# Cross attention: the maximum is subtracted on the vector engine, three tiles ahead, instead of on GpSimd

### Which function is being tuned?

```python
kvx = jnp.einsum('bsi,oi->bso', cond, w_kv_x)
kx, vx = jnp.split(kvx, 2, axis=-1)
kx = _ln(kx.reshape(b, sc, g, d), kxln_w, kxln_b)
vx = vx.reshape(b, sc, g, d)
xout = _gqa(qx, kx, vx).reshape(b, s, nh * d)
...
def _gqa(q, k, v):
    scale = 1.0 / np.sqrt(q.shape[-1])
    scores = jnp.einsum('bsghd,btgd->bghst', q, k) * scale
    p = jax.nn.softmax(scores, axis=-1)
    return jnp.einsum('bghst,btgd->bsghd', p, v)
```

### Which lines change?

GpSimd no longer subtracts Mb from the scores. VectorE does, with the same operation on the same tiles: three tiles before its loop over tiles, and in the loop tile t + 3 before the work on tile t. The semaphore that ScalarE's exponential waits for is now raised by VectorE. GpSimd goes straight to the low parts of the last two context chunks, in the last sequence as well.

```diff
+        AHEAD = 3
...
-                pool.wait_ge(S["m_spread"], 2 * b + 1)
-                for t in range(TT):
-                    pool.tensor_tensor(Sx[:, t, :], Sx[:, t, :], Mb[0:TP, :], ALU.subtract)\
-                        .then_inc(S["m_shifted"], 1)
-                    if t == TT - 3 and not has_next:
-                        low_ctxn(b, 2)
-                if has_next:
-                    low_ctxn(b, 2)
+                low_ctxn(b, 2)
                 low_ctxn(b, 3)
...
+            def shift_scores(b, t):
+                if t == 0:
+                    dve.wait_ge(S["m_spread"], 2 * b + 1)
+                dve.tensor_tensor(Sx[:, t, :], Sx[:, t, :], Mb[0:TP, :], ALU.subtract)\
+                   .then_inc(S["m_shifted"], 1)
+
...
                 if has_next:
                     key_sums(b + 1, 2)
                     key_sums(b + 1, 3)
+                for t in range(AHEAD):
+                    shift_scores(b, t)
                 for t in range(TT):
+                    if t + AHEAD < TT:
+                        shift_scores(b, t + AHEAD)
                     if has_next and 4 + t < TT:
                         key_sums(b + 1, 4 + t)
```

### Where does the old version spend its time?

One profiled execution on the slowest core, in us unless ns is written; L12 is line 12 of the kernel. 1 busy time (PEld: TensorE's weight loads), 2 busy tenths in 40 slices (PEclk: granted clock), 3 DMA queues, 4 the chain that ended last, 5 costly groups with the idle time before them and its releaser, 6 DMA issues. The chain is left out here.

```text
span 1686.0 us, 17773 instructions
## 1 busy us (share of the span) xinstructions
PE 1395.7 (83%) x6346; PEld 1056.5 (63%) x6346; DVE 1187.2 (70%) x1414; ACT 647.5 (38%) x1002; POOL 495.6 (29%) x207
## 2 busy tenths in 40 slices
PE   7415998899999899899898998998957788676778
PEld 3312545578788688697796886886856754343345
DVE  6976665667877968968878779779679366443443
ACT  2114555433543443534524434534333413231211
POOL 1930000212723614525327127136165200010000
PEclk9657889899999999999999998998988889787889
DMA  6000002021011010010010110100220311325510
GB/s 242 1 0 0 22 23 84 23 109 37 9 48 29 10 56 18 18 56 9 28 56 9 40 35 9 47 27 9 78 94 19 140 48 44 119 74 161 159 44 11
DMA packets 23263, 86.28 MB, mean 51 GB/s; under 512 B 1912, under 2 KB 2024, under 8 KB 21240
## 3 DMA queue, kind: packets, MB, share of 16 engines
q1 hardware_dynamic: 23216, 85.66, 15.4%
HBM read 79.69 MB, written 5.96 MB: 51 GB/s over the span
## 5 line engine op out<-in xcount | busy, mean ns | idle before, releaser
L618 POOL TENSOR_TENSOR Sx<-Sx,Mb 125x896 f32<-125x896 f32 x96 | 256.2, 2704 | 40.5 <-ACT Mb L879 40.5
L1216 PE MATMUL PS<-Ph,ctxn_high 125*128 125x448 f32 x384 | 155.1, 404 | 72.8 <-DVE Pl L1866 65.9
L784 ACT ACTIVATE sqx<-PS 125x512 f32<-125x512 f32 x192 | 107.9, 596 | 222.1 <-DVE kss L1827 136.0
L1866 DVE TENSOR_TENSOR Pl<-Sx,Ph 125x896 fp32r<-125x896 f32 x96 | 169.8, 1769 | 13.4 <-ACT Ph L801 10.3
L595 POOL TENSOR_TENSOR ctxn_low<-ctxn_raw,ctxn_high 125x768 fp32r<-125x768 f32 x32 | 70.2, 2195 | 340.4 <-ACT ctxn_high L777 340.4
L1216 PE MATMUL PS<-wkh,ctxT_high 128*125 128x512 f32 x384 | 155.7, 406 | 3.8 <-ACT sqx L784 2.6
L1827 DVE TENSOR_REDUCE kss<-sqx 125x4 f32<-125x512 f32 x192 | 122.6, 680 | 44.9 <-ACT sqx L784 40.2
L1217 PE MATMUL PS<-wkl,ctxT_high 128*125 128x512 f32 x384 | 153.6, 400 | 0.0
L1218 PE MATMUL PS<-wkh,ctxT_low 128*125 128x512 f32 x384 | 153.2, 399 | 0.0
L1218 PE MATMUL PS<-Ph,ctxn_low 125*128 125x448 f32 x384 | 148.9, 388 | 0.0
L1217 PE MATMUL PS<-Pl,ctxn_high 125*128 125x448 f32 x384 | 148.8, 388 | 0.0
(11 more groups left out here) (310 smaller groups left out, 2720.9 us busy)
## 6 DMA issues: line engine op xcount, KB each, us to landing
ctxT_raw<-in_ctxT SPq DMA_DIRECT2D x32, 375.0 KB, 3.0
ctxn_raw<-in_ctxn SPq DMA_DIRECT2D x32, 375.0 KB
e_ctxT<-in_ctxT SPq DMA_DIRECT2D x8, 1500.0 KB, 23.0
e_ctxn<-in_ctxn SPq DMA_DIRECT2D x8, 1500.0 KB
wproj_raw<-in_wproj SPq DMA_DIRECT2D x2, 2048.0 KB, 11.3
qx_d<-qxTi SPq DMA_DIRECT2D x4, 896.0 KB, 3.8
qxb<-qx_d SPq DMA_DIRECT2D x8, 448.0 KB, 6.5
wx_q<-in_wx_q SPq DMA_DIRECT2D x1, 2048.0 KB, 12.6
```

The source lines that it names most:

```text
L618: pool.tensor_tensor(Sx[:, t, :], Sx[:, t, :], Mb[0:TP, :], ALU.subtract)\
L784: act.activation(sqx[:, k, :], PS[0:TP, 2 * (t % 2) + k, :], ACT.Square)\
L1216: pe.matmul(out, high, rhs_high, start=start, stop=False)
L1866: dve.tensor_tensor(Pl[:, t, :], Sx[:, t, :], Ph[:, t % PRING, :].bitcast(F32), ALU.subtract)\
```

### How long did it take before?

| | before |
|---|---|
| time, median of 3 runs | 1688.89 us (1686.23 to 1691.06) |
| span of the profiled execution (its time, first to last instruction) | 1686.0 us |
| TensorE matmul (PE) busy | 1395.7 us, 83% |
| TensorE weight load (PEld) busy | 1056.5 us, 63% |
| VectorE (DVE) busy | 1187.2 us, 70% |
| ScalarE (ACT) busy | 647.5 us, 38% |
| GpSimd (POOL) busy | 495.6 us, 29% |
| mean granted TensorE clock | 0.907 of full speed |

### What was expected?

TensorE sets the pace but waits for VectorE's Pl, slowed by GpSimd's subtractions. Seven sequences at 8 us give 56 us, the last about 5, together 61 us off: 1628 us, range 1606 to 1658.

### Did it help?

Run time went down by 2.7%.

The changed kernel takes 1641.26 us (median of 4 runs, 1640.33 to 1645.03) beside 1688.75 us before (median of 4): a ratio of 0.973, 95% interval 0.9709 to 0.9751, 47.5 us less. The forecast was 1628 us, with 1606 to 1658 as its range.

The account below looks back on a forecast made before the run.

Parts of the forecast that it names:

- Cause of the gain: Exponential phase: GpSimd's subtractions on the same scores slow VectorE; removal saves 1.8 us a tile on Pl, some 0.5 on the sum.
- the rival that the exponentials were merely waiting for GpSimd's slow pace: Exponential phase, set up with the experiments: overlap cost little; giving GpSimd subtractions nobody awaits leaves 1636 to 1650 us.
- First three tiles: Tiles 0 to 3 of a sequence: vector tile 5.2 to 5.7 us, so tile 3's product begins 8.5 us earlier.
- The three subtractions ahead of the loop: Sequence start: they cost 3.3 us, offset by about 2 us idle and 1.8 off Pl; first product begins about when it did.
- what is lost again behind tile 3: Behind tile 3: a little is lost where the vector tile is longer than TensorE's, leaving 8 us a sequence.
- The other side: VectorE's queue: subtractions delay first Pl and key sums 1 to 2 us a sequence beyond the gain; about 1700 us; slower 0.04.

### Why the forecast had the direction and the mechanism, and 13 us too much gain

**Cause of the gain: confirmed.** The main cause of the 47.5 us is that GpSimd's subtractions held VectorE up while both worked on SBUF operands. In the sequence read closely, the fourth, with GpSimd subtracting, VectorE's Pl (the low part of a tile's exponentials, without which TensorE can't make the tile's product) took 2.85 to 2.90 us four times (1.09 without), three rounding steps 3.00, 2.53 and 2.31 us (1.08, 0.62 and 0.39), the running sum 1.60 to 1.62 (1.08): some 15 us of VectorE's time, more than the 13.7 us that twelve subtractions now cost it. When twelve subtractions of the same shape were given back to GpSimd on data that nobody reads, the changed kernel went from 1641.3 to 1771.9 us. That run also answers the rival that the exponentials were merely waiting for GpSimd's slow pace: nobody waited for those twelve, and they cost 18.7 us a sequence. In the kernel before VectorE waited for the exponential itself only once, 6.1 us in the last sequence, which has no key work to fill the time; there the rival has a part. And the forecast spoke of GpSimd working on the same scores; those twelve worked on other data in SBUF, and the hold-up was the same.

A second, smaller part was not forecast: over the whole phase VectorE waited 10.3 us for Ph, the rounded high part of the exponentials, before the change and 0.3 after it.

The Trainium skill says in "SBUF — State Buffer", section "Who interferes with whom", that a VectorE instruction with two SBUF inputs contends with a GpSimd instruction that reads SBUF, that cast, copy and tensor-scalar can, and that a reduction does not. The traces agree: tensor-tensor on two SBUF tiles 1.09 us alone and up to 2.9 beside GpSimd, a tensor-scalar 0.62 and 2.5, key sums 1.27 us for two in either case. The same page of the Trainium skill also has it, in section "SBUF: two separate sides", that one engine waits for the other's whole instruction instead of sharing bandwidth; the eight-column subtraction that took 1.81 us beside GpSimd and 0.16 alone bears that out.

**First three tiles: right, a little better than forecast.** The forecast put tile 3's product 8.5 us earlier; against tile 0's product it came 9.1 us earlier, at 5.3 us a tile (forecast 5.2 to 5.7). The three subtractions ahead of the loop did not delay the first Pl, as was argued: it ended 9.6 us after VectorE had filled the diagonals by which the maximum is spread, before 10.3.

**The step that was mis-sized: what is lost again behind tile 3.** The forecast took TensorE for the pace from tile 3 on, so that of 8.5 us about 0.5 would be lost. Six of 10.7 us were lost in the sequence shown: from Pl of tile 3 to Pl of tile 11 VectorE needed 26.8 us before and 32.8 us after. TensorE's 5.3 us a tile holds only up to tile 5, because the keys of the next sequence run out there; behind it TensorE has one product a tile (2.6 us for that of tile 5), and VectorE is the pace again. After the change TensorE's last wait in this sequence is 0.88 us for Pl of tile 9, and from there it runs the last three products without a wait. Five of the twelve subtractions lie behind Pl of tile 3, and they take 1.0, 1.0, 2.7, 1.0 and 1.0 us from start to start, 6.7 us in all. The long one met a context low part that GpSimd makes at that moment; before the change the sum of tile 6 met it (1.55 instead of 1.08 us). Cutting the last three subtractions to 8 of 896 columns alone took 20.7 us off the changed kernel; if TensorE had been the pace there, it would have taken nothing off.

So the sum for one sequence is that of VectorE's queue over the whole phase, not over its first tiles. In the sequence shown the change took away about 17.9 us (7.2 on Pl, 5.7 on rounding, 2.4 on the sum and its first copy, 0.5 more on the sum of tile 6, 2.1 of time that it stood idle ahead of the first Pl) and put in 13.7 us for twelve subtractions: 4.2 us, where 4.7 were measured. The six middle sequences, the second to the seventh, gained 6.2 us on the mean, the first 3.4 and the last, which has no keys to make, 10.4; the forecast had 8 for each of the first seven and 5 for the last. That the last gained twice its forecast, for no reason that was given, hid some of the miss.

**The other side.** A delay of the first Pl or of the key sums by more than the hold-up gives back did not come: every sequence gained. The subtractions do cost, though: with nearly all of their columns left out the changed kernel took 1597.5 us, so 43.8 us of the time after hang on their place on VectorE.

The kernel before ended its six middle sequences between 62.3 and 65.2 us after the diagonals, while the one after is at 57.6 in each. The four longest are those in which VectorE waited 1.0, 1.0, 3.4 and 3.7 us for Ph of tile 10. ScalarE makes it behind a context chunk whose transfer it waited for, 1.5 to 2.7 us in each of the six, and it began that Ph 59.6 to 61.0 us after the diagonals in these four and at 57.9 and 58.4 in the other two; after the change it waited for no such transfer. What stays open is why the transfers came at different times, and the 3.2 us by which the profiled execution after entered the phase later, since no changed instruction of the phase lies ahead of it.

### What carries over to other kernels?

Before work is moved from GpSimd to VectorE, add up what GpSimd's operation costs VectorE while both run: here, in the sequence read closely, 13.7 us of added work displaced 17.9 us of hold-up and waiting. Then take the added work over the whole phase up to its last hand-over, not up to the first tile at which the other engine keeps up: a phase whose key work runs out half-way changes its pace-setter there. A gain read at one tile is a gain only if it is still there at the last one.

### What did the runs show of the hardware?

A very small VectorE instruction can cost more than a large one does alone: a subtraction of 125x8 took 1.81 us behind a GpSimd instruction, and one of 125x896 1.09 us with GpSimd idle. Making the instruction small did not take it out of GpSimd's way.

At tile 6 the late Pl cost TensorE more than the wait. Windows of the kernel after, around the 3.41 us that TensorE stood at tile 6 (stretch, length, then busy us and count by engine, granted clock, DMA share, GB/s):

```profile
790.00:804.00 14.00, 14.00 (x66) 11.89 (x64) 13.86 (x15) 7.67 (x11) 2.56 (x1) 1.00 0.07 25
804.00:807.60 3.60, 0.21 (x2) 0.00 (x0) 3.56 (x6) 2.72 (x4) 0.00 (x0) 0.88 0.19 59
807.60:813.20 5.60, 5.58 (x15) 4.94 (x16) 5.57 (x8) 2.20 (x4) 0.00 (x0) 0.50 0.08 31
813.40:818.00 4.60, 4.56 (x22) 3.78 (x20) 4.53 (x4) 4.55 (x6) 2.32 (x1) 0.98 0.00 0
```

Behind the wait the granted clock is 0.50, the 1.2 GHz level, for 5.6 us, in which TensorE got through 15 recorded matmuls, where the 4.6 us after it held 22 at 0.98. Here VectorE was the later of the two anyway, for TensorE waits 0.88 us for it again at tile 9, so this is not a term of the sum.
